# Graph attention, layer 0: the broadcast row scores of passes two to four come from TensorE transposes of a repeated column, in place of loads from memory

**Profile.** One profiled execution on the slowest core, in us unless ns is written; L12 is line 12 of the kernel. 1 busy time (PEld: TensorE's weight loads), 2 busy tenths in 40 slices (PEclk: granted clock), 3 DMA queues, 4 the chain that ended last, 5 costly groups with the idle time before them and its releaser, 6 DMA issues.

```text
span 619.4 us, 9536 instructions; the slowest of 8 cores (616.4 to 619.4 us)
## 1 busy us (share of the span) xinstructions
PE 589.2 (95%) x3510; PEld 195.9 (32%) x3510; DVE 569.0 (92%) x883; ACT 433.8 (70%) x942; POOL 3.6 (1%) x8
## 2 busy tenths in 40 slices
PE   4599999989899989989999999999999999999997
PEld 3425323223223223223322233332232233332324
DVE  6799797997999699999999999999999999999775
ACT  3977889787867658653868867855956888666432
POOL 0000000000000000000000000000000000000001
PEclk9799999989899989999999999999999999999999
DMA  8999999999999953000003000000000000000000
GB/s 258 296 339 300 336 342 342 304 344 339 310 342 348 326 190 138 2 1 1 1 2 123 15 0 2 1 1 1 2 1 1 1 1 1 2 0 2 2 1 12
DMA packets 11765, 77.84 MB, mean 126 GB/s; under 512 B 2137, under 2 KB 2169, under 8 KB 3138
## 3 DMA queue, kind: packets, MB, share of 16 engines
q1 hardware_dynamic: 11714, 77.18, 37.3%
HBM read 76.88 MB, written 0.29 MB: 125 GB/s over the span
## 4 chain that ended last, share of the span: by engine, by line
PE 56%; DMA 20%; DVE 11%; ACT 7%; issue 5%; POOL 0%; DVEq 0%; SPq 0%; ACTq 0%; POOLq 0%
PE ps L1540 33%; DMA raw<-in_adj 19%; PE ps L1547 17%; ACT pos L389 4%; DVE T L881 3%; DVE T L1014 3%; PE ps L1577 1%; DVE T0s L1014 1%; ACT bt L482 1%; PE ps L1342 1%; PE ps L1229 1%; DMA xs<-in_x 1%; PE ps L1219 1%; POOL O L369 0%; DVE stat L786 0%
## 5 line engine op out<-in xcount | busy, mean ns | idle before, releaser
L1014 DVE SCALAR_TENSOR_TENSOR T<-R,th,M 128x512 f32<-128x512 f32 x336 | 226.8, 739 | 1.3 <-PE ps L1540 1.1
L881 DVE SCALAR_TENSOR_TENSOR T<-r,th,pos 128x1024 f32<-128x1024 f32 x128 | 157.6, 1275 | 16.3 <-ACT pos L389 11.9
L636 ACT ACTIVATE Ws<-h,bt 128x64 f32<-128x64 f32 x512 | 130.7, 336 | 54.7 <-PE ps L1547 30.7
L1540 PE MATMUL ps<-T,Ws 128*64 128x512 f32 x672 | 153.5, 602 | 0.1
L389 ACT ACTIVATE pos<-raw 128x2048 bf16<-128x2048 int32 x64 | 121.0, 1907 | 39.1 <-DMA raw<-in_adj 38.7
L1342 PE MATMUL ps<-T,wh 128*64 128x512 f32 x512 | 125.4, 625 | 7.6 <-DVE T L881 7.6
L1014 DVE SCALAR_TENSOR_TENSOR T0s<-R,th,M 128x512 f32<-128x512 f32 x176 | 120.1, 740 | 6.7 <-PE ps L1547 6.7
L1547 PE MATMUL ps<-T,bt 128*32 128x512 f32 x672 | 80.3, 597 | 2.1 <-DVE T L1014 2.1
L1540 PE MATMUL ps<-T0s,Ws 128*64 128x512 f32 x352 | 80.5, 597 | 0.1
L1540 PEld LDWEIGHTS ps<-T,Ws 128*64 128x64 f32 x672 | 46.2, 138 | 101.7 <-issue 95.2
L626 ACT ACTIVATE M<-Mt,onesF 128x512 bf16<-128x512 bf16 x64 | 46.2, 722 | 37.1 <-DVE T L1014 22.7
(11 more groups left out here) (218 smaller groups left out, 279.4 us busy)
## 6 DMA issues: line engine op xcount, KB each, us to landing
raw<-in_adj SPq DMA_DIRECT2D x64, 1024.0 KB, 19.4
R<-row_scores SPq DMA_DIRECT2D x3, 2048.0 KB, 9.2
r<-layer_row_scores SPq DMA_DIRECT2D x3, 512.0 KB, 21.7
xs<-in_x SPq DMA_DIRECT2D x2, 512.0 KB, 5.2
A0s<-in_qkv SPq DMA_DIRECT2D x1, 390.0 KB
bt<-in_a SPq DMA_DIRECT2D x1, 256.0 KB
row_scores<-sT SPq DMA_DIRECT2D x1, 144.0 KB
bt<-in_Pw SPq DMA_DIRECT2D x1, 128.0 KB
```

The lines of the kernel that those rows point to most:

```text
L636: w = nc.scalar.activation(Ws[:, u, h, :], h0[:, jt, :], ACT.Copy, scale=dd[:, jt, S * H + h:S * H + h + 1])
L881: nc.vector.scalar_tensor_tensor(out=T0[:, num % TS, :], in0=r0[:, p % 2, :], scalar=th0[:, jt:jt + 1], in1=pos[:, (p * NG1 + jt // UJ) % ...
L1014: p = nc.vector.scalar_tensor_tensor(out=T[u][:, h, :], in0=R[g % 2][:, h, :], scalar=th[:, jt, S * H + h:S * H + h + 1], in1=M[:, u, :], ...
L1540: last = nc.tensor.matmul(ps[p0:p0 + F, 3 * Q + hh // 2, :], Ws[:, u, h, :], T[u][:, h, :], start=(jt == j0), stop=(jt == j1 - 1))
```

**Old kernel.**

| | before |
|---|---|
| median of three runs | 621.29 us |
| profiled execution, device time | 621.25 us |
| its span, slowest core | 619.4 us (cores 616.4 to 619.4) |
| PE busy | 589.2 us (95%), 3510 matmuls |
| DVE busy | 569.0 us (92%) |
| ACT busy | 433.8 us (70%) |
| DMA queue q1 | 77.18 MB, 37.3% of 16 engines' span |
| chain that ended last | PE 56%, DMA 20%, DVE 11%, ACT 7%, issue 5% |

**Reference program.**

```python
h = jnp.maximum(_layernorm(x, axis=-1), 0.0)          # x: 4096 x 64
x = x + _L0_gnn_ref(h, adj, L0_gnn_W, L0_gnn_a)       # adj: 4096 x 4096 int32
h = jnp.maximum(_layernorm(x, axis=-1), 0.0)
x = x + _L1_gnn_ref(h, adj, ...)                      # 8 heads, 8 edge classes

def _L0_gnn_ref(inputs, adj, W, a):
    Wh = inputs @ W
    a_src = a[:F_out, 0]
    a_dst = a[F_out:, 0]
    e = (Wh @ a_src)[:, None] + (Wh @ a_dst)[None, :]
    e = jnp.where(e > 0, e, ALPHA * e)
    scores = jnp.where(adj > 0, e, NEG_BIG)
    attention = jax.nn.softmax(scores, axis=1)
    h_prime = attention @ Wh
    return jax.nn.elu(h_prime)
```

**Patch.** The store of the scores (`srow`, `s1_dram`) and the three broadcast loads of 512 KB are gone, and with them TensorE's transpose of the scores and ScalarE's copy of it. Instead, in each of passes one to three, TensorE makes the next pass's scores in two halves of 512 rows: four 128x128 transposes of a score column repeated 128 times, into bank 2 of PSUM, between the two parts of steps 4 and 8 of the pass's 16. ScalarE adds the shift and applies the relu to each half as it reads it from PSUM, at its places 3 and 5 of the pass's 8 (before, the whole was done at place 6), and then takes the exponential of both halves. The second half waits on TensorE until ScalarE has read the first (`rrow_z`).

```diff
--- before.py
+++ after.py
@@ -70,7 +70,6 @@
     WH_BANK = (5, 6, 7, 4, 0, 1, 2, 3)
 
     out_v = out.rearrange("(b p) f -> p b f", p=P)
-    s1_dram = nc.dram_tensor("layer1_row_scores", (NT, P), f32).ap()
     s_dram = nc.dram_tensor("row_scores", (KH, CH), f32).ap()
 
     ctx = ExitStack()
@@ -105,7 +104,6 @@
         a0s = sb(ctx, "a0s", [F, 2], f32)
         hm = sb(ctx, "hm", [P, P], f32)
         sel = sb(ctx, "sel", [P, 2], f32)
-        srow = sb(ctx, "srow", [NT, P], f32)
         th0 = sb(ctx, "th0", [P, NT], f32)
         d0 = sb(ctx, "d0", [P, NT], f32)
         d0e = sb(ctx, "d0e", [P, NT], f32)
@@ -217,8 +215,6 @@
         dshift, dexp, sel_made, w0e_v, w0e_s = (sem("dshift"), sem("dexp"), sem("sel_made"), sem("w0e_v"),
                                                 sem("w0e_s"))
         rrow_ps, rrow_z, rrow_done = sem("rrow_ps"), sem("rrow_z"), sem("rrow_done")
-        srow_ps, srow_sb, srow_st = sem("srow_ps"), sem("srow_sb"), sem("srow_st")
-        rrow_ld = [sem(f"rrow_ld{s}") for s in range(2)]
         raw_ld = [sem(f"raw_ld{s}") for s in range(RS)]
         cast_done, t0_made, t0_used, den_used = sem("cast_done"), sem("t0_made"), sem("t0_used"), sem("den_used")
         sq_made, flag_in, flag_tr, flag_sum, flag_done = (sem("sq_made"), sem("flag_in"), sem("flag_tr"),
@@ -299,27 +295,12 @@
                 sp.dma_start(w0b[t * F:(t + 1) * F, t, 0:F], W0).then_inc(ld_w0, 16)
             sp.dma_start(a0s[:, :], a0).then_inc(ld_w0, 16)
 
-            def load_rows1(p):
-
-                if p >= 2:
-                    sp.wait_ge(t0_made, (p - 1) * NT)
-                src = s1_dram[p * IB2:(p + 1) * IB2, :].rearrange("t i -> (t i)")
-                sp.dma_start(r0[:, p % 2, :], src.partition_broadcast(P)).then_inc(rrow_ld[p % 2], 16)
-
             for u in range(NU1):
                 if u == 4:
                     sp.dma_start(qkv[:, :, :], QKV).then_inc(ld_w1, 16)
                     sp.dma_start(av[:, :, :, :], a1).then_inc(ld_w1, 16)
                     sp.dma_start(pw[:, :, :], Pw).then_inc(ld_w1, 16)
                     sp.dma_start(pb[:, :], Pb.partition_broadcast(P)).then_inc(ld_pb, 16)
-                if u == RS + 4:
-                    sp.wait_ge(srow_sb, 1)
-                    sp.dma_start(s1_dram, srow[:, :]).then_inc(srow_st, 16)
-                if u == RS + 6:
-                    sp.wait_ge(srow_st, 16)
-                    load_rows1(1)
-                if u >= 4 * NG1 and u % (2 * NG1) == 0:
-                    load_rows1(u // (2 * NG1))
                 if u >= RS:
                     sp.wait_ge(cast_done, u - RS + 1)
                     if u - RS < 2 * NG1 and (u - RS) % 2 == 0:
@@ -389,17 +370,18 @@
                 nc.scalar.activation(pos[:, u // 2 % PN, :, u % 2 * CH:(u % 2 + 1) * CH], raw[:, u % RS, :, :], ACT.Relu)\
                     .then_inc(cast_done, 1)
 
-            def rows_r(p):
-
-                r = r0[:, p % 2, :]
-                if p == 0:
-                    act.wait_ge(rrow_ps, 1)
-                    nc.scalar.activation(r[:, 0:CH], ps[:, 5, :], ACT.Relu, bias=dm[:, 1:2]).then_inc(rrow_z, 1)
-                else:
-                    act.wait_ge(rrow_ld[p % 2], 16 * ((p + 1) // 2))
-                    nc.scalar.activation(r, r, ACT.Relu, bias=dm[:, 1:2]).then_inc(rrow_z, 1)
-                act.wait_ge(rrow_z, p + 2)
-                nc.scalar.activation(r, r, ACT.Exp, scale=-(1.0 - SLOPE)).then_inc(rrow_done, 1)
+            def rows_half(p, half):
+
+                r = r0[:, p % 2, half * CH:(half + 1) * CH]
+                act.wait_ge(rrow_ps, 2 * p + half if p > 0 else 1)
+                if p > 0:
+                    act.wait_ge(t0_made, (p - 1) * NT)
+                nc.scalar.activation(r, ps[:, 2 if p > 0 else 5, :], ACT.Relu, bias=dm[:, 1:2]).then_inc(rrow_z, 1)
+
+            def rows_exp(p):
+
+                act.wait_ge(rrow_z, 2 * p + 2)
+                nc.scalar.activation(r0[:, p % 2, :], r0[:, p % 2, :], ACT.Exp, scale=-(1.0 - SLOPE)).then_inc(rrow_done, 1)
 
             def values0(t0, t1):
 
@@ -434,12 +416,11 @@
             cast(1)
             act.wait_ge(dshift, 1)
             nc.scalar.activation(th0[:, :], d0[:, :], ACT.Exp, scale=1.0 - SLOPE).then_inc(dexp, 1)
-            rows_r(0)
+            rows_half(0, 0)
+            rows_exp(0)
             nc.scalar.activation(d0e[:, :], d0[:, :], ACT.Exp, scale=SLOPE).then_inc(dexp, 1)
             cast(2)
             cast(3)
-            act.wait_ge(srow_ps, 1)
-            nc.scalar.activation(srow[:, :], ps[0:NT, 4, 0:P], ACT.Copy).then_inc(srow_sb, 1)
             cast(4)
             cast(5)
             act.wait_ge(dexp, 2)
@@ -566,8 +547,11 @@
                         own_out()
                     if p == 2 and g == 4:
                         t_out(1)
-                    if p < NP - 1 and g == 6:
-                        rows_r(p + 1)
+                    if p < NP - 1 and g == 3:
+                        rows_half(p + 1, 0)
+                    if p < NP - 1 and g == 5:
+                        rows_half(p + 1, 1)
+                        rows_exp(p + 1)
                 else:
                     if p == 0 and g == 1:
                         h_positive()
@@ -1259,12 +1243,19 @@
             nc.tensor.transpose(ps[0:1, 7, 0:P], dm[:, 0:1], identF[:, :]).then_inc(dmax_tr, 1)
             pe.wait_ge(dmax_top, 1)
             nc.tensor.matmul(ps[:, 7, P:P + 1], ones_row[:, :], dtop[:, :], start=True, stop=True).then_inc(dmax_ps, 1)
-            nc.tensor.transpose(ps[0:NT, 4, 0:P], wh[:, :, F], identF[:, :]).then_inc(srow_ps, 1)
+
+            def rows_next(q, half):
+
+                if half > 0 or q > 1:
+                    pe.wait_ge(rrow_z, 2 * q + half)
+                for b in range(IB):
+                    t = q * IB2 + half * IB + b
+                    last = nc.tensor.transpose(ps[:, 2, b * P:(b + 1) * P], wh[:, t, F:F + 1].to_broadcast([P, P]), identF[:, :])
+                last.then_inc(rrow_ps, 1)
 
             def weights_qk(w):
 
                 pe.wait_ge(ld_w1, 48)
-                pe.wait_ge(srow_sb, 1)
                 for c in range(DC):
                     last = nc.tensor.transpose(ps[:, 3 + w, c * (F + 1):(c + 1) * (F + 1)], qkv[:, w, c * P:(c + 1) * P],
                                                identF[0:F + 1, 0:F + 1])
@@ -1468,6 +1459,8 @@
                                 value_bias()
                         if p == 0 and jq == 7 and part == 0:
                             value_weights()
+                        if p < NP - 1 and jq in (4, 8) and part == 0:
+                            rows_next(p + 1, jq // 8)
                         if p > 0 and jq in (2, 3) and part == 0:
                             sums_T(p - 1, jq - 2)
 
```

**After the run.** Run time went down by 1.2%.

| | before | after |
|---|---|---|
| median, same chip | 621.11 us (620.4 to 621.59) | 613.5 us (613.25 to 613.83) |
| ratio to before, 95% interval | | 0.9879 (0.9862 to 0.9896) |
| span, slowest core | 619.4 us | 611.5 us |
| first operation of layer 1 on DVE | 238.1 us | 229.9 us |
| start of ScalarE's last cast | 221.6 us | 212.8 us |

The kernel is 7.6 us (1.2%) faster. The last three rows are read from the slowest core of each profile. All of the gain is won in layer 0: from the first operation of layer 1 to the end the profile shows 619.4 - 238.1 = 381.3 us before and 611.5 - 229.9 = 381.6 us after. One of the six executions of a kernel further down, the one with the three loads put back, took 675.9 us with the four cores of one die at a granted clock of 0.89; it is left out of the numbers.

What follows compares the result with a forecast made beforehand. The prediction took the adjacency stream and a nearly full TensorE to bound layer 0. TensorE's 7.5 us of idle time less 3.9 for transposes gave 3.6, less 0.6 for a wait: -3.0 us, 618.3 us, range 614.8 to 622.0.

Steps and rivals of the forecast that it cites:

- the adjacency's stream is on the path: In layer 0 the adjacency keeps the DMA engines at a share of 0.99 to 1.00; ScalarE's casts wait 38.7 us.
- the loads cost their bytes: In the adjacency's queue, three removed broadcast loads of 0.52 MB each were priced at 4.6 us, at 342 to 346 GB/s.
- the last adjacency load would land 5 to 6 us earlier: In layer 0's adjacency stream, removing the loads (4.6 us) and store (another 1 us) would bring its end forward 5 to 6 us.
- the store's wait gives back 1 us: The queue waits for the store before its next adjacency load; removing this should return another 1 us, an estimate.
- TensorE gains nearly all of its 7.5 us of idle time: In three starved stretches of layer 0, an earlier stream would remove nearly all of TensorE's 7.5 us of idle time.
- pays 3.9 us for the transposes: On TensorE, six added groups of four transposes, at 0.65 us per group, would cost 3.9 us in all.
- 0.6 us for a wait: On TensorE, some 0.6 us would be lost while the second half waits for ScalarE's read of the first.
- share the limit: In layer 0 TensorE was taken to be nearly as full as the adjacency stream, both limiting where the change acts.
- a cost of the lower clock: In TensorE's starved stretches, the granted clock of 0.91 to 0.94 was estimated to cost perhaps 2 us more.
- the worst case: TensorE waits for ScalarE's late read, its clock falls, ending near 623.5 us; slower by over 0.2% had chance 0.12.

**Why the direction was right and the size too small.**

The kernel went from 621.11 to 613.5 us, 7.6 us or 1.2% faster; the prediction was 618.3 us, with a lower bound of 614.8. The main cause is the three broadcast loads of 512 KB. They travelled in the same queue as the adjacency, whose stream set the pace of layer 0. With three broadcast loads of this size alone put back into the kernel after, from `x` into a buffer that nobody reads, the ratio to the kernel before rose from 0.9879 to 0.9962: 5.2 us, about 69% of the gain. The rest is not shown by a run.

**That the adjacency's stream is on the path: right.** ScalarE waited 38.7 us for it before and 14.2 us after, and the DMA's part of the chain that ended last fell from 20% to 1%. With the loads put back it was 23% again.

**That the loads cost their bytes, 4.6 us, and the last adjacency load would land 5 to 6 us earlier: too small.** ScalarE's last cast started 8.8 us earlier on the slowest core (221.6 to 212.8 us), 8.9 in the mean of eight. In three stretches of 12 us, in each of which one of the loads passes, the DMA engines of a core moved 10.50 MB before and 12.10 MB after. With the 1.57 MB of the loads taken off the first, the adjacency had lost 9.2 us at its 343 GB/s. Three loads of the same shape from `x`, put back into the kernel after, took 5.8 us from it by the same sum, and three plain loads, each partition with its own 4 KB of the adjacency, 6.2 us (a ratio of 0.9972). So a load of this shape cost somewhat more than its bytes, one shared source was no dearer than distinct rows there, and the real loads, from the stored scores, were the dearest. Why they were, no run shows.

The Trainium skill, in "DMA: Bandwidth & Descriptors", section "Why small descriptors are slow (HBM only)", gives a fixed overhead of about three cycles per packet, beside 32 bytes per cycle. By that page a packet of 4 KB would take 131 cycles and one of 8 KB 259, an estimate, so about half. This case's traces differ: by the estimate from the bytes moved, a packet of 8 KB held an engine for 0.38 us, one of 4 KB from `x` for 0.28 and one of 4 KB from the stored scores for 0.37 to 0.42, and the measurement decides.

**That the store's wait gives back 1 us: wrong.** With the store and the wait alone put back the kernel took 613.24 us, the same as without them, and beside the loads, where the queue waited 6.9 us for the store, they added nothing measurable either (ratios of 0.9958 and 0.9962).

**That TensorE gains nearly all of its 7.5 us of idle time, pays 3.9 us for the transposes and 0.6 us for a wait, 3.0 us in all: this is the step that failed, by what it left out of the gain.** The size of the added work was right: six groups of four transposes, 3.9 us busy in the trace. Taking it off was right too, but only because the pace changed hands. With the transposes alone added to the kernel before they were free: the ratio was 0.9999 (0.999 to 1.0009). So, against the prediction, TensorE did not share the limit then. With the transposes made twice in the kernel after, their busy time rose by 2.6 us and the span of the slowest core by 2.8 (the kernel's time by 3.8 us, about 2.3 to 5.3). The idle time was nearly right: from 28 us to the start of layer 1 it fell from 8.0 to 0.8 us on the slowest core. What was missing is that TensorE's own work also took less time once it was fed. The prediction named a cost of the lower clock, put it at perhaps 2 us and then left it at nothing in the sum. Measured, the 512 products over `T0` and `wh` took 121.0 us in place of 125.4 on the slowest core, and in the mean of eight cores all of TensorE's other work took 3.7 us less, 2.2 of them in these products. The whole account in these means is 7.9 us of idle time, plus 3.7, less 3.9 for the transposes: 7.7 us, by which layer 1 starts earlier. The granted clock fits the missing term: it was 0.91, 0.94 and 0.91 in the three stretches of 20 us in which TensorE of the slowest core idled before, and 1.00 in all three after. How much of the 3.7 us it makes up was not tested alone.

By the Trainium skill, "TensorE: Matmul & The Clock Gate", section "What's actually happening", the array runs at 1.2 or 2.4 GHz and it is activity that releases the slower level. This case's trace agrees: a product took 592 ns in most places and up to 1116 ns at most, and the reduced clock stood in the stretches where TensorE had idled.

**That TensorE would lose 0.6 us, or in the worst case much more, waiting for ScalarE's read of the first half: this did not show.** TensorE was busy without a gap from 40 to 220 us in the profile after. That ScalarE was far enough ahead of it by then, since TensorE was now the slower of the two, fits this but was not tested.

**What stays open.** With loads and store both back, and the scores still made by TensorE, the ratio is 0.9958 (0.9942 to 0.9975), not 1. Some 0.4% come from elsewhere. What still differs there is ScalarE's work on the scores, at two earlier places in a pass in place of one. The loads differ too: the ones put back read `x`, and the stream lost 5.8 us to such loads where it lost 9.2 us to the real ones, from the stored scores into the buffer of the row scores. Either could be the source of the rest; no run separates them.

**What to carry to other kernels.**

Price a side load that shares a saturated queue by what the trace shows of the main stream while it passes, not by its bytes: here 1.57 MB of side loads took 9.2 us from the stream, where their bytes are 4.6 us. When such a load is put back for a test, let it read the same source and fill the same buffer: loads of the same shape from elsewhere took only 5.8 us. Where two engines are nearly full, ask first which one sets the pace: work added to the other is free until the change hands the pace over, and from then on costs its full length. When a change ends the starving of TensorE, add to its idle time what its slowed work cost as well.

**What the runs showed of the hardware.**

Beside the adjacency's packets of 8 KB, 128 packets of 4 KB cost more than their bytes, and how much differed from load to load: over three stretches of 12 us a core moved 12.10 MB with the adjacency alone, 11.67 in all with one load from `x` in each and 10.50 with the loads from the stored scores. Whether the source or the buffer that they fill makes that difference was not tested. A source in `x` that all 128 partitions share was no dearer than distinct rows of the adjacency (ratios of 0.9962 and 0.9972 with three such loads put back). A queue that waits for a 16 KB store to land cost nothing measurable (a ratio of 0.9862 with the wait, 0.9879 without; beside the loads 0.9958 and 0.9962).
